# Slot inputs ahead of the last transposes, copies shared by two engines, and a narrower mask with split scores

### What is the reference?

```python
def _L0_ffn_ref(x, norm_g, norm_b, slot_g, slot_b, scale, slot_embeds, Wg, bg, Wu, bu, Wd, bd):
    x = _layernorm(x, norm_g, norm_b)
    se = _layernorm(slot_embeds, slot_g, slot_b) * scale
    logits = jnp.einsum('bnd,esd->bnes', x, se)
    dispatch = jax.nn.softmax(logits, axis=1)
    combine = jax.nn.softmax(logits.reshape(x.shape[0], x.shape[1], -1), axis=-1)
    slots = jnp.einsum('bnd,bnes->besd', x, dispatch)
    gate = jax.nn.gelu(jnp.einsum('besd,edf->besf', slots, Wg) + bg[None, :, None, :], approximate=False)
    up = jnp.einsum('besd,edf->besf', slots, Wu) + bu[None, :, None, :]
    eout = jnp.einsum('besf,efo->beso', gate * up, Wd) + bd[None, :, None, :]
    eout = eout.reshape(eout.shape[0], -1, eout.shape[-1])
    return jnp.einsum('bns,bso->bno', combine, eout)

def _L2_xattn_ref(x, mem, Wq, Wkv, Wout, bout):
    ...
    dots = jnp.einsum('bhid,bhjd->bhij', q, k) * scale
    mask = j_idx > i_idx + mem_len
    dots = jnp.where(mask[None, None], -jnp.inf, dots)
    attn = jax.nn.softmax(dots, axis=-1)
    ...
```

### Which lines change?

In the feed-forward of layer 0 TensorE's order of transposes to tokens first (T) and slot inputs (S) goes from T0 T1 T2 T3 S0 S1 S2 S3 to T0 S0 T1 T2 S1 T3 S2 S3. VectorE makes the copies of T0 and T1, and later those of the transposed weights of lanes 0 and 2, whose banks the gate and up products of the first two experts use; ScalarE keeps those of lanes 2 and 3, and of lanes 1 and 3. New semaphores carry VectorE's copies, and the first two down products wait for ScalarE's. VectorE's maxima, divisions and copies are interleaved. In the attention of layer 2 the mask covers only the 128 token columns of each head, and each score product is split into a context part (2 times 77 columns) and a token part (2 times 128).

```diff
--- before.py
+++ after.py
@@ -484,11 +484,14 @@
     LANES = 4
     TURNS = B // LANES
     s = semaphores(nc, ctx, "f0", "w vecs se se_stats se_mv se_ve se_r se_n se_ps gs bs set stats mv var_eps rstd x1 "
-                   "stats2 mv2 var_eps2 rstd2 x2 xg xs xst_ps xst lt_ps lt_max lt_neg lt_exp lt_r dt d_ps d "
-                   "sl_ps sl l_ps l_max l_neg c ct_ps ct gu_ps gelu h eo_ps eot eoe_ps eo y_ps yr yg free")
+                   "stats2 mv2 var_eps2 rstd2 x2 xg xs xst_ps xst lt_ps lt_max lt_neg lt_exp lt_r dt d_ps d_v d "
+                   "sl_ps sl l_ps l_max l_neg c ct_ps ct_v ct gu_ps gelu h eo_ps eot eoe_ps eo y_ps yr yg free")
 
     def nth(turn, lane):
         return turn * LANES + lane + 1
+
+    def nth_2(turn, i):
+        return turn * 2 + i + 1
 
     def nth_e(turn, e):
         return turn * E + e + 1
@@ -559,17 +562,27 @@
                         mm = pe.matmul(ps[l][:, c // 4, c % 4 * S:c % 4 * S + S], set_[:, c, :], lane[l].xst[:],
                                        start=True, stop=True)
                     mm.then_inc(s.lt_ps, 1)
-                for l in range(LANES):
+                def token_first(l):
                     pe.wait_ge(s.dt, nth(t, l))
                     for c in range(NC):
                         mm = pe.transpose(ps[l][:, c // 4, c % 4 * 128:c % 4 * 128 + 128], lane[l].t[:, c, :], m.ident[:])
                     mm.then_inc(s.d_ps, 1)
-                for l in range(LANES):
-                    pe.wait_ge(s.d, nth(t, l))
+
+                def slots(l):
+                    pe.wait_ge(s.d_v if l < 2 else s.d, nth_2(t, l % 2))
                     for n in range(2):
                         mm = pe.matmul(ps[l][:, n, :], lane[l].xs[:], lane[l].d[:, 512 * n:512 * n + 512],
                                        start=True, stop=True)
                     mm.then_inc(s.sl_ps, 1)
+
+                token_first(0)
+                slots(0)
+                token_first(1)
+                token_first(2)
+                slots(1)
+                token_first(3)
+                slots(2)
+                slots(3)
                 for l in range(LANES):
                     pe.wait_ge(s.sl, nth(t, l))
                     for n in range(2):
@@ -585,7 +598,7 @@
                 def gate_up(e):
                     k = e % 2
                     if e < 2:
-                        pe.wait_ge(s.ct, nth(t, 2 * k + 1))
+                        pe.wait_ge(s.ct_v, nth_2(t, k))
                     else:
                         pe.wait_ge(s.h, nth_e(t, e - 2))
                     rhs = sl_all[:, :, SE * e:SE * e + SE]
@@ -597,7 +610,9 @@
                 def down(e):
                     k = e % 2
                     pe.wait_ge(s.h, nth_e(t, e))
-                    if e >= 2:
+                    if e < 2:
+                        pe.wait_ge(s.ct, nth_2(t, e))
+                    else:
                         pe.wait_ge(s.eot, nth_e(t, e - 2))
                     for c in range(2):
                         mm = pe.matmul(eo_ps[k], wd[:, e, c, :], hh[k][:, c, :], start=(c == 0), stop=(c == 1))
@@ -633,17 +648,25 @@
                         ex = act.activation(lane[l].t[:, c, :], ps[l][:, c // 4, c % 4 * S:c % 4 * S + S], ACT.Exp,
                                             bias=lane[l].tneg[:, c:c + 1], accum_out=lane[l].sum[:, c:c + 1])
                     ex.then_inc(s.lt_exp, 1)
-                for l in range(LANES):
+                def token_first(l):
                     act.wait_ge(s.d_ps, nth(t, l))
                     act.copy(lane[l].d, flat(ps[l])).then_inc(s.d, 1)
-                for l in range(LANES):
+
+                def slots(l):
                     act.wait_ge(s.sl_ps, nth(t, l))
                     act.copy(lane[l].sl, flat(ps[l])).then_inc(s.sl, 1)
+
+                slots(0)
+                token_first(2)
+                slots(1)
+                token_first(3)
+                slots(2)
+                slots(3)
                 for l in range(LANES):
                     act.wait_ge(s.l_neg, nth(t, l))
                     act.activation(lane[l].d, flat(ps[l]), ACT.Exp, bias=lane[l].neg[:], accum_out=lane[l].csum[:]
                                    ).then_inc(s.c, 1)
-                for l in range(LANES):
+                for l in (1, 3):
                     act.wait_ge(s.ct_ps, nth(t, l))
                     act.copy(lane[l].t, ps[l][:].rearrange("p b (c n) -> p (b c) n", c=4)).then_inc(s.ct, 1)
                 for e in range(E):
@@ -742,22 +765,47 @@
                               ).then_inc(s.set, 1)
 
             def turn(t, ahead):
-                for l in range(LANES):
+                def peak(l):
                     logits = ps[l][:].rearrange("p b (c n) -> p (b c) n", c=4)
                     dve.wait_ge(s.lt_ps, nth(t, l))
                     dve.tensor_reduce(lane[l].mx[:], logits, AX.X, ALU.max).then_inc(s.lt_max, 1)
                     dve.wait_ge(s.lt_max, nth(t, l))
                     dve.tensor_scalar(lane[l].tneg[:], lane[l].mx[:], -1.0, None, ALU.mult).then_inc(s.lt_neg, 1)
-                for l in range(LANES):
+
+                def divide(l):
                     dve.wait_ge(s.lt_exp, nth(t, l))
                     dve.reciprocal(lane[l].r[:], lane[l].sum[:]).then_inc(s.lt_r, 1)
                     dve.wait_ge(s.lt_r, nth(t, l))
                     dve.tensor_tensor(lane[l].t, lane[l].t, bcast(lane[l].r[:], S), ALU.mult).then_inc(s.dt, 1)
-                for l in range(LANES):
+
+                def token_first(l):
+                    dve.wait_ge(s.d_ps, nth(t, l))
+                    dve.tensor_copy(lane[l].d, flat(ps[l])).then_inc(s.d_v, 1)
+
+                def slot_peak(l):
                     dve.wait_ge(s.l_ps, nth(t, l))
                     dve.tensor_reduce(lane[l].cmx[:], ps[l][:], AX.XY, ALU.max).then_inc(s.l_max, 1)
                     dve.wait_ge(s.l_max, nth(t, l))
                     dve.tensor_scalar(lane[l].neg[:], lane[l].cmx[:], -1.0, None, ALU.mult).then_inc(s.l_neg, 1)
+
+                def slot_first(l):
+                    dve.wait_ge(s.ct_ps, nth(t, l))
+                    dve.tensor_copy(lane[l].t, ps[l][:].rearrange("p b (c n) -> p (b c) n", c=4)).then_inc(s.ct_v, 1)
+
+                peak(0)
+                peak(1)
+                peak(2)
+                divide(0)
+                peak(3)
+                token_first(0)
+                divide(1)
+                divide(2)
+                token_first(1)
+                divide(3)
+                for l in range(LANES):
+                    slot_peak(l)
+                slot_first(0)
+                slot_first(2)
 
                 def hidden(e):
                     k = e % 2
@@ -1310,13 +1358,15 @@
                     pe.wait_ge(s.front_r, front_at[("qb", n)] + 1)
                 if 4 * b + u:
                     pe.wait_ge(s.mx, 4 * b + u)
+                out = [s_ps[:, k, 0:2 * SK].rearrange("p (j n) -> p j n", n=SK) for k in range(2)]
                 for k in range(2):
-                    pe.matmul(s_ps[:, k, 0:2 * SK], m.identb[:], m.causal[:].unsqueeze(1).broadcast_to([S, PAIR, SK]),
+                    pe.matmul(out[k][:, :, SC:SK], m.identb[:], m.causal[:, SC:SK].unsqueeze(1).broadcast_to([S, PAIR, S]),
                               start=True, stop=False)
-                for k in range(2):
-                    row = slice(32 * (2 * half + k), 32 * (2 * half + k) + 32)
-                    mm = pe.matmul(s_ps[:, k, 0:2 * SK], qt[n % 2][row, st, l, :], km[n % 2][row, l, st, :, :],
-                                   start=False, stop=True)
+                for part, last in ((slice(0, SC), False), (slice(SC, SK), True)):
+                    for k in range(2):
+                        row = slice(32 * (2 * half + k), 32 * (2 * half + k) + 32)
+                        mm = pe.matmul(out[k][:, :, part], qt[n % 2][row, st, l, :], km[n % 2][row, l, st, :, part],
+                                       start=False, stop=last)
                 mm.then_inc(s.s_ps, 1)
 
             def transpose_low(b):
```

### What did one profiled run look like?

How to read it: one execution, slowest core, us unless ns; L and a number is a source line. 1 busy time by engine, 2 the same in 40 slices (tenths; PEclk the granted TensorE clock), 3 DMA queues, 4 the chain that set the end, 5 groups by cost and what they waited for, 6 DMA issues and landing times. The chain is left out here.

```text
span 2853.5 us, 48446 instructions
## 1 busy us (share of the span) xinstructions
PE 2407.6 (84%) x18499; PEld 1675.2 (59%) x18574; DVE 1594.0 (56%) x4423; ACT 1271.1 (45%) x2498; POOL 609.0 (21%) x756
## 2 busy tenths in 40 slices
PE   5999999599989989997899998999999456888361
PEld 2777777477777777876566664455555223655341
DVE  4999999554454544545666664444444573454401
ACT  3667666255544554454433231333333473444130
POOL 2444444100000000003200003222221234120414
PEclk9999999799999999999999999999999556999586
DMA  2000000200000000001000000000000002000122
GB/s 82 4 2 3 3 3 1 99 1 0 0 0 0 0 0 0 0 0 45 1 1 0 0 1 11 2 2 1 2 2 2 1 0 67 2 2 2 45 62 70
DMA packets 33210, 36.94 MB, mean 13 GB/s; under 512 B 5136, under 2 KB 27056, under 8 KB 32432
## 3 DMA queue, kind: packets, MB, share of 16 engines
q1 hardware_dynamic: 25344, 22.08, 2.4%
q10 hardware_dynamic: 5680, 8.75, 1.0%
q0 software_dynamic: 2048, 4.20, 0.5%
HBM read 26.62 MB, written 8.39 MB: 12 GB/s over the span
## 5 line engine op out<-in xcount | busy, mean ns | idle before, releaser
L146 POOL TENSOR_TENSOR f_rstd<-f_var,minus_half 128x1 f32<-128x1 f32 (+1 forms) x136 | 79.8, 604 | 985.4 <-DVE f_var L128 805.9
L1598 DVE TENSOR_REDUCE a_low<-a_s 128x4 f32<-128x820 f32 x128 | 129.4, 1011 | 230.4 <-PE a_s L1318 230.4
L768 DVE SCALAR_TENSOR_TENSOR f_hh<-f_ps,f_bu,f_hg 128x256 f32<-128x256 f32 x256 | 111.3, 479 | 166.6 <-ACT f_hg L652 166.6
L652 ACT ACTIVATE f_hg<-f_ps,f_bg 128x256 f32<-128x256 f32 x256 | 106.7, 470 | 207.0 <-PE f_ps L594 206.9
L1067 ACT ACTIVATE f_silu<-f_up 128x512 f32<-128x512 f32 x128 | 76.4, 597 | 227.4 <-PE f_up L1015 227.4
L1143 DVE TENSOR_TENSOR f_hid<-f_silu,f_up 128x512 f32<-128x512 f32 x128 | 87.9, 687 | 108.2 <-ACT f_silu L1067 106.2
L603 PE MATMUL f_ps<-f_hh,f_wd 128*128 128x256 f32 x512 | 133.1, 382 | 16.3 <-DVE f_hh L768 16.3
L1024 PEld LDWEIGHTS f_y<-f1w_w,f_hid 128*128 128x128 f32 x1024 | 123.1, 192 | 26.8 <-issue 26.8
L594 PE MATMUL f_ps<-f_sl_all,f_wg 128*128 128x256 f32 x512 | 133.1, 382 | 5.8 <-ACT f_t_all L648 5.8
L1014 PE MATMUL f_up<-f_xt,f1w_w 128*128 128x512 f32 x256 | 133.4, 603 | 2.9 <-DVE f_hid L1143 2.8
L1015 PE MATMUL f_up<-f_xt,f1w_w 128*128 128x512 f32 x256 | 131.5, 595 | 0.0
(11 more groups left out here) (450 smaller groups left out, 5965.6 us busy)
## 6 DMA issues: line engine op xcount, KB each, us to landing
f1w_w<-in_L_ffn_W ACTq DMA_DIRECT2D x3, 1024.0 KB, 7.1
f_wg<-in_L_ffn_Wg SPq DMA_DIRECT2D x1, 2048.0 KB, 9.2
f_wu<-in_L_ffn_Wu SPq DMA_DIRECT2D x1, 2048.0 KB, 13.6
f3w_w<-in_L_ffn_w ACTq DMA_DIRECT2D x1, 2048.0 KB, 8.0
f_rows_in<-f_zeros SPq DMA_DIRECT2D x4, 512.0 KB, 4.0
f_rows<-f_rows_in SPq DMA_DIRECT2D x8, 256.0 KB, 4.5
f_rows_out<-f_rows SPq DMA_DIRECT2D x8, 256.0 KB, 2.3
out_x<-x_res SPq DMA_DIRECT2D x1, 2048.0 KB, 8.7
```

Of the source, the lines that this page charges most:

```text
L146: pool.tensor_tensor(out, in_, m.minus_half[0:in_.shape[0], 0:n], ALU.pow).then_inc(done, 1)
L652: ge = act.activation(hg[e % 2][:, c, :], gate_ps[e % 2][:, c, :], ACT.Gelu, bias=bg[:, e, c:c + 1])
L768: mul = dve.scalar_tensor_tensor(hh[k][:, c, :], up_ps[k][:, c, :], bu[:, e, c:c + 1], hg[k][:, c, :], ALU.add, ALU.mult)
L1598: dve.tensor_reduce(low_g, s_ps[:, :, 0:2 * SK].rearrange("p g (j n) -> p g j n", j=PAIR), AX.X, ALU.max, negate=True).then_inc(s.mx, 1)
```

### How long did it take before?

| what | before |
|---|---|
| median of the runs | 2863.31 us |
| profiled execution, its own time | 2855.18 us |
| its span | 2853.5 us |
| TensorE matmul busy, of the span | 2407.6 us (84%) |
| VectorE / ScalarE busy, of the span | 1594.0 us (56%) / 1271.1 us (45%) |
| granted TensorE clock, whole span | 0.924 |
| granted TensorE clock, 660 to 690 us and 690 to 735 us | 0.94 and 1.00 |
| layer 0 feed-forward, ScalarE exponentials (line 633), 256 | 89.4 us, mean 455 ns |
| its copies of a lane's two banks, 32 at each of lines 638, 641, 648 | means 1173, 1012, 1026 ns |
| layer 2 attention, weight loads of the scores (line 1318) | mean 188 ns |

### Faster or slower?

Change in run time: -1.4%.

The kernel after takes 2822.31 us (median of 4 runs, 2816.74 to 2825.99) against 2861.69 us of before (median of 4): a ratio of 0.9859, 95% interval 0.9837 to 0.9881, so 39 us or 1.4% less. The forecast was 2827 us.

A forecast was written before the change was run, and what follows sets the result against it. TensorE was taken as close to full in layer 0's feed-forward, with its waits there to be won. Layer 0's 32 us and layer 2's 4 us gave 2863 - 36 = 2827 us, range 2806 to 2850 us.

The forecast's parts named there:

- slot inputs moved ahead of the last division: Layer 0's feed-forward: two of four slot inputs run before lane 3's transposes, so the stage ends about 2.5 us earlier.
- The last lane's division: Layer 0's feed-forward: VectorE's second copy and the reordering push lane 3's division back by about 0.7 us.
- this loss: Layer 0's first slot inputs run slow if the clock drops in new idle time: some 1.7 us a turn, 14 us.
- The start of the experts: Layer 0's feed-forward: ScalarE has two copies of 1.0 us fewer before the first Gelu, 1.5 us a turn won.
- Layer 2 was forecast at 4 us: Layer 2's scores: narrower mask gains up to 22 us in 128 units, further instructions eat most, 4 us won.
- the four further weight loads: Layer 2's scores: four more instructions a unit, with weight loads, eat most of the mask's gain of up to 22 us.
- the 0.17 assumed: Layer 2: mask shrinks from 820 to 512 columns a unit, so 0.17 us of its 0.46 us before the scores goes.
- The forecast of a slower kernel: Layer 2: four further weight loads of 188 ns all exposed, 0.58 us a unit, 74 us, 2905 us; slower given 0.09.
- the 32 forecast: Layer 0's feed-forward: slot inputs and start of the experts together win 4.0 us a turn, 32 us in 8 turns.

### Why was the prediction right, and which terms of it were mis-sized?

The main cause of the 39 us: in each turn of layer 0's feed-forward TensorE now runs two of the four lanes' slot inputs while it would wait for the last lane's softmax division, with VectorE copying what these products read. That takes the stretch from the first logits product to the logits with tokens on the partitions from 24.06 to 21.18 us (22.7 us in three turns where the clock fell), and the rest of a turn, with the experts, became 1.45 us shorter. Together that is 29.3 us in 8 turns. The narrower mask of layer 2 gives another 9 to 12 us. Each part alone did its share: layer 0's took 0.93% off, layer 2's 0.38%, both together 1.41%.

- **The order and VectorE's copies only pay together.** The prediction took them as one step, slot inputs moved ahead of the last division, and that is what the runs show. With VectorE's copies but TensorE's old order the stretch took 24.4 to 26.4 us: relieving ScalarE is worth nothing while the slot inputs stand behind the last transposes. With the new order but the copies on ScalarE it took 27.3 to 28.4 us, since ScalarE is in its exponentials until the end and TensorE waited 6.17 us for the first copy. VectorE's new order of maxima and divisions was in both of these kernels, so what it gives by itself is not shown.
- **The size of that step** was forecast as 2.5 us a turn. The term was off in two ways. The last lane's division was to come 0.7 us later because of VectorE's copies and new order; it came 0.2 us later, so an undisturbed turn gained 2.88 us. Against that, the clock fell in three of eight turns and those gained 1.35 us. The prediction named this loss at 1.7 us a turn and left it out of the sum; it was 1.5 us, 4.6 us in all. In a slow turn the granted clock stood at 0.50 (1.2 GHz) while lane 0's slot inputs ran, 3.52 us against 1.98 us for the same four product instructions. Filling the two waits ahead of them with products that nothing uses brought every turn from the second on to 88.00 us, which shows the waits as the cause of the fall; why it comes only in every second turn stays open. The Trainium skill, page "TensorE: Matmul & The Clock Gate", section "HAM oscillation — how this bites in real kernels", describes a kernel in which a wait between bursts of products puts the array back to half rate, so that each burst starts slow. The trace agrees on the slow start, but here it comes in three turns of eight, behind waits of 1.10 and 1.38 us with 1.09 us of transposes between them.
- **The start of the experts**, forecast as 1.5 us a turn, gave 1.45 us, and it kept that value (65.80 us instead of 67.25 from the logits with tokens on the partitions to the end of the turn) in every kernel where VectorE made the two later copies, whatever the order ahead of it. TensorE's wait before the first gate product went from 5.8 us in 8 turns to nothing, that before the first down product from 16.3 to 13.5 us. No run took these two copies back alone, so the cause is read from the waits.
- **Layer 2 was forecast at 4 us and gave about 9 (profiled stretch) to 12** (1.48 us in each of 8 groups of 16 units; with this part alone the kernel took 2853.4 us instead of 2865.2). The step that failed is that the four further weight loads of a unit would eat most of the narrower mask's gain. With the scores split and the mask left wide, 16 units took 56.14 us against 56.03: a unit pays 0.007 us for its split. The mask itself was worth 0.13 us a unit at its start (0.46 to 0.33 us), less than the 0.17 assumed, and 0.10 us of it came through in the steady part. The Trainium skill, the same page, section "Step-by-step: what each phase is for", says that loads of weights are pulled ahead of products in flight where their row groups don't conflict or they go to the background weight buffer. The trace agrees: eight loads of 183 ns each overlap and take 0.56 us together, within the 0.89 us that the scores held TensorE with four.
- **The forecast of a slower kernel** (all four loads exposed, 0.58 us a unit) fell with the same measurement.

So the total, forecast 2827 and measured 2822 us, hides two errors that partly cancel: layer 0 gave 2.7 us less than the 32 forecast, layer 2 some 5 to 8 us more than the 4. That it came within 5 us is in part luck.

What stays open: why 0.03 us of the 0.13 us a unit is not seen in the steady part. One interval of the 16 grew, from 6.31 us with the wide mask to 6.44 us. In it TensorE waits 1.26 us with the wide mask and 1.52 us with the narrow one, and goes on 0.1 us after GpSimd's two selections (AFFINE_SELECT) end in both. So GpSimd seems to set this interval, but no run singled it out.

### What carries over to other kernels?

When an engine waits for the last lane of a chain, look for later-stage work of the first lanes, and check who makes its input: here the order paid up to 2.9 us a turn only because VectorE, and not the engine that was the cause of the wait, made the copies. When work moves into a wait, look at what clock it will run at: products placed behind two short waits ran at the lower clock in three turns of eight (3.52 instead of 1.98 us), while the transposes that ran slow there before had slack. Judge a long loop by its steady period (54.55 against 56.03 us), since the whole stretch of one and the same layer 2 code took 431 to 440 us, with the clock at its start and end.

### What did the runs show of the hardware that I had not expected?

- The clock fell in every second turn only, with the same two waits (1.10 and 1.38 us, 1.09 us of transposes between them) in all turns. With the second wait at 6.0 to 6.2 us, where ScalarE made the copies, it fell in all eight. With the waits filled it stayed at 1.00 in this stretch from the second turn on.
- At layer 2's first scores the clock was 0.58 to 0.66 of full speed in the first 20 us and 0.57 to 1.00 in the next 20, though TensorE was busy for most of both (17.1 and 18.3 of 20 us where the clock was 0.58 and 0.57). For how long differed between executions: the first 16 units took 56.1 to 61.6 us in the eight traces.
- Four further weight loads a score unit on 32 rows, 183 ns each, cost 0.007 us.
- A copy of 128 x 1024 from PSUM took VectorE 1.22 us. ScalarE took 1.01 us for most of its copies of that size and 1.20 to 1.25 us for others. Many of the longer ones overlapped a VectorE division or copy of the same size, but others that did so took 1.01 us, so the reason stays open.
